# Third attention block of a graph network: off-edge weights of 1/8 made in the softmax instead of by separate products

## What was changed

LEAST is 1/(8*FAR). NADJ now holds FAR = 2**123 off the edges and 0 on them. It is added to the maxima, so that every exponential off the edges is 0 and so is their sum; the logarithm takes the sum plus 2**-40. The share of a place is the larger of NADJ and the inverse sum, and an exponential is raised to at least LEAST before it is multiplied by the share, which gives 1/8 off the edges. The products with NADJ are gone. The blocks of INSIDE are placed anew, heads_out comes four units behind the scores and ahead of INSIDE, all value biases are added ahead of a unit's sums, GpSimd's second sum waits for the next unit's raised maxima, and the last unit is weighed and multiplied in two halves of four heads. ScalarE takes the second half's output out of PSUM before two square roots instead of between them.

```diff
--- before.py
+++ after.py
@@ -34,6 +34,8 @@
 AT_QUERIES = 7
 AHEAD = 3
 NEG = -1000000000.0
+FAR = 2.0 ** 123
+LEAST = 1.0 / H / FAR
 EPS = 1e-05
 SCALE = HD ** -0.5
 R = 4
@@ -43,8 +45,8 @@
 
 UNIT_HEADS = [0, 2, 1, 3, 4, 6, 5, 7]
 LATER_TURNED = {1: 2, 2: 3}
-INSIDE = [[("K", 1), ("Q", 0)], [("K", 2), ("Q", 1)], [("K", 3), ("V", 0)], [("Q", 2), ("Q", 3), ("V", 1)],
-          [("V", 2)], [("V", 3)], [], []]
+INSIDE = [[("K", 1), ("Q", 0)], [("K", 2), ("Q", 1)], [("K", 3), ("Q", 2)], [("Q", 3), ("V", 0)], [("V", 1)],
+          [("V", 2)], [("V", 3)], []]
 INSIDE_BANK = {("K", 1): 0, ("Q", 0): 2, ("K", 2): 1, ("Q", 1): 3, ("K", 3): 0, ("V", 0): 1, ("Q", 2): 2, ("Q", 3): 3,
                ("V", 1): 2, ("V", 2): 3, ("V", 3): 2}
 INSIDE_ORDER = [name for names in INSIDE for name in names]
@@ -220,6 +222,7 @@
         ident = sb("ident", [P, P])
         ones_row = sb("ones_row", [1, P])
         eps = sb("eps", [P, 1])
+        floor = sb("floor", [P, 1])
         st = sb("st", [P, STAT_SLOTS, 8])
         mv = sb("mv", [P, STAT_SLOTS, 2])
         last_st = sb("last_st", [P, 2, 6])
@@ -370,6 +373,8 @@
         log_ready = sem("log_ready")
         inverse_ready = sem("inverse_ready")
         notadj_ready = sem("notadj_ready")
+        floor_set = sem("floor_set")
+        top_raised = sem("top_raised")
         out_stored = sem("out_stored")
 
         block = ctx.enter_context(nc.Block())
@@ -491,6 +496,7 @@
             pool.tensor_copy(ident_16[:, :], ident[:, :]).then_inc(consts, 1)
             pool.memset(ones_row[:, :], 1.0).then_inc(consts, 1)
             pool.memset(eps[:, :], EPS).then_inc(consts, 1)
+            pool.memset(floor[:, :], 2.0 ** -40).then_inc(floor_set, 1)
             def add_counts(g, q, base):
 
                 pool.wait_ge(count_ready, g + 1)
@@ -565,7 +571,7 @@
                 pool.wait_ge(x_ready, NB + b + 1)
                 resid(RB[:, b, :], X[:, b, :], "bo2")
             for b in range(NB):
-                pool.tensor_scalar(NADJ[:, b, :], A_DS[:, b, :], 0.0, 1.0 / H, ALU.is_equal,
+                pool.tensor_scalar(NADJ[:, b, :], A_DS[:, b, :], 0.0, FAR, ALU.is_equal,
                                    ALU.mult).then_inc(notadj_ready, 1)
 
             def add_values(m):
@@ -574,17 +580,16 @@
 
             pool.wait_ge(loads["bv2"], 16)
             for u in range(NU - 1):
-                if 4 <= u < 6:
-                    add_values(u - 2)
+                if u >= 3:
+                    add_values(u - 3)
                 pool.wait_ge(soft_exp, u + 1)
                 if u >= 2:
                     pool.wait_ge(soft_ready, u - 1)
                 e, t = sT[:, u % 4, :, :], sum_tree[:, u % 2, :, :]
                 link(pool.tensor_tensor(t, e[:, 0:4, :], e[:, 4:8, :], ALU.add))
+                pool.wait_ge(top_raised, u + 2)
                 link(pool.tensor_tensor(t[:, 0:2, :], t[:, 0:2, :], t[:, 2:4, :], ALU.add))
                 pool.tensor_tensor(t[:, 0, :], t[:, 0, :], t[:, 1, :], ALU.add).then_inc(soft_sum, 1)
-                if 2 <= u < 4:
-                    add_values(u - 2)
             pool.wait_ge(loads["b22"], 16)
             pool.wait_ge(h_ready, 2 * NB)
             for b in range(NB):
@@ -798,8 +803,11 @@
 
             def invert(u):
 
+                if u == 0:
+                    act.wait_ge(floor_set, 1)
                 act.wait_ge(soft_sum, u + 1)
-                act.activation(sum_tree[:, u % 2, 3, :], sum_tree[:, u % 2, 0, :], ACT.Ln).then_inc(log_ready, 1)
+                act.activation(sum_tree[:, u % 2, 3, :], sum_tree[:, u % 2, 0, :], ACT.Ln,
+                               bias=floor[:, :]).then_inc(log_ready, 1)
                 act.wait_ge(log_ready, u + 1)
                 act.activation(sum_tree[:, u % 2, 3, :], sum_tree[:, u % 2, 3, :], ACT.Exp,
                                scale=-1.0).then_inc(inverse_ready, 1)
@@ -829,9 +837,9 @@
                     take_inside(name)
             invert(NU - 1)
             act.preload_act_table_set("sqrt_and_others")
-            for i in range(2):
+            take_out(1)
+            for _ in range(NB // 2):
                 std()
-                take_out(1, (i,))
             for b in range(NB // 2):
                 act.wait_ge(side_full, 2 + b + 1)
                 act.activation(XT[:, :, b * P:(b + 1) * P], bank[b].rearrange("p (k n) -> p k n", k=NB),
@@ -1280,14 +1288,18 @@
             link(dve.tensor_scalar(cnt_d[:, :], cnt_d[:, :], 1.0, None, ALU.max))
             link(dve.reciprocal(rc[:, 1, :], cnt_d[:, :]))
 
-            def edges_of(u):
-                return A_DS[:, u % NB, u // NB * UN:(u // NB + 1) * UN]
+            def no_edges(u):
+                return NADJ[:, u % NB, u // NB * UN:(u // NB + 1) * UN]
 
 
             def center(u):
                 wait_full(dve, ("ST", u, H // 2 - 1))
                 link(dve.tensor_reduce(top, ring_all[:, :, :].rearrange("p r (i n) -> p n (r i)", n=UN), AX.X,
                                        ALU.max))
+                if u < NB:
+                    dve.wait_ge(notadj_ready, u + 1)
+                dve.tensor_tensor(top, top, no_edges(u), ALU.add).then_inc(top_raised, 1)
+                dve.wait_ge(top_raised, u + 1)
                 if 4 <= u < NU - 1:
                     dve.wait_ge(head_done, H - 1 + u - 3)
                 if u == NU - 1:
@@ -1301,11 +1313,15 @@
 
                 e = sT[:, u % 4, :, :]
                 dve.wait_ge(inverse_ready, u + 1)
-                link(dve.scalar_tensor_tensor(out=share, in0=edges_of(u), scalar=0.0, in1=sum_tree[:, u % 2, 3, :],
-                                              op0=ALU.is_gt, op1=ALU.mult))
-                dve.tensor_tensor(e, e, share.rearrange("p (h n) -> p h n", h=1).broadcast_to([P, H, UN]),
-                                  ALU.mult).then_inc(soft_ready, 1)
-                dve.wait_ge(soft_ready, u + 1)
+                link(dve.tensor_tensor(share, no_edges(u), sum_tree[:, u % 2, 3, :], ALU.max))
+                parts = 2 if u == NU - 1 else 1
+                for i in range(parts):
+                    h = slice(i * H // parts, (i + 1) * H // parts)
+                    dve.scalar_tensor_tensor(out=e[:, h, :], in0=e[:, h, :], scalar=LEAST,
+                                             in1=share.rearrange("p (h n) -> p h n", h=1).broadcast_to(
+                                                 [P, H // parts, UN]),
+                                             op0=ALU.max, op1=ALU.mult).then_inc(soft_ready, 1)
+                dve.wait_ge(soft_ready, u + parts)
 
             for u in range(NU):
                 center(u)
@@ -1635,23 +1651,18 @@
 
                 return bank[2 * half + j // 2][:, j % 2 * UN:(j % 2 + 1) * UN]
 
-            def others_out(u):
-                m, half = u % NB, u // NB
-                pe.wait_ge(values_ready, NB + m + 1)
-                pe.wait_ge(notadj_ready, m + 1)
-                for j in range(H // 2):
-                    nc.tensor.matmul(out_of(j, half), cols(VB, m, j), NADJ[:, m, half * UN:(half + 1) * UN],
-                                     start=(m == 0 and j % 2 == 0), stop=False, skip_group_check=True)
-
             def heads_out(u):
                 m, half = u % NB, u // NB
                 if half == 0:
-                    others_out(u)
+                    pe.wait_ge(values_ready, NB + m + 1)
                 pe.wait_ge(soft_ready, u + 1)
                 for h in range(H):
+                    if u == NU - 1 and h == H // 2:
+                        pe.wait_ge(soft_ready, NU + 1)
                     last = nc.tensor.matmul(out_of(h // 2, half)[h % 2 * HD:(h % 2 + 1) * HD, :],
                                             VB[:, m, h * HD:(h + 1) * HD], sT[:, u % 4, UNIT_HEADS.index(h), :],
-                                            start=False, stop=(m == NB - 1), skip_group_check=True)
+                                            start=(m == 0 and h // 2 % 2 == 0), stop=(m == NB - 1),
+                                            skip_group_check=True)
                     if m == NB - 1 and h % 4 == 3:
                         last.then_inc(out_full, 1)
                 if m < NB - 1:
@@ -1696,20 +1707,17 @@
                 scores(u)
                 if u == 0:
                     wait_emptied(pe, ("X2T", NB - 1))
+                if u >= NB:
+                    heads_out(u - NB)
                 if u == NU - 1:
-                    for later in range(NB + 1, NU):
-                        others_out(later)
+                    heads_out(NB)
                 if u == NU - 1:
                     pe.wait_ge(loads["wo2"], 16)
                     side_product(0)
                 for name in INSIDE[u]:
                     inside(name)
-                if u >= 3:
-                    heads_out(u - 3)
-                if u == NU - 2:
-                    others_out(NB)
             side_product(1)
-            for u in range(NU - 3, NU):
+            for u in range(NB + 1, NU):
```

## The program it belongs to

```python
scores = jnp.einsum('nhd,mhd->nhm', q, k) / np.sqrt(HEAD)
adj = jnp.zeros((N, N), jnp.float32).at[edge_index[0], edge_index[1]].set(1.0)
scores = jnp.where(adj[:, None, :] == 0, -1000000000.0, scores)
attn = jax.nn.softmax(scores, axis=1)
attn_out = jnp.einsum('nhm,mhd->nhd', attn, v).reshape(N, D_OUT)
attn_out = attn_out @ Wo + bo
h1 = _layer_norm(x + attn_out, g1, be1)
ff = jax.nn.relu(h1 @ W1 + b1) @ W2 + b2
return _layer_norm(h1 + ff, g2, be2)
```

## The kernel as it stood

| | us |
|---|---|
| time, median of 3 runs | 474.84 |
| the profiled execution's own time | 475.59 |
| its span in the trace | 473.6 |
| PE busy in the span | 453.5 (96%) |
| DVE busy in the span | 300.5 (63%) |
| first scores of unit 0 begin (L1670) | 277.18 |
| DVE's reduce begins: units 0, 1, 2 | 279.32, 286.75, 294.17 |
| heads_out of units 5 to 7 begins, the output projection behind it begins | 356.01, 361.34 |
| PE busy, 277 to 362 us | all of it |
| DVE busy: 314 to 326, 326 to 338, 338 to 350, 350 to 362 us | 8.84, 10.67, 11.54, 11.73 of 12 each |

### One profiled run, no edit

How to read it: one execution, slowest core, us unless ns; L and a number is a source line. 1 busy time by engine, 2 the same in 40 slices (tenths; PEclk the granted TensorE clock), 3 DMA queues, 4 the chain that set the end, 5 groups by cost and what they waited for, 6 DMA issues and landing times.

```text
span 473.6 us, 7088 instructions
## 1 busy us (share of the span) xinstructions
PE 453.5 (96%) x2289; PEld 284.2 (60%) x2289; DVE 300.5 (63%) x639; ACT 202.4 (43%) x394; POOL 146.1 (31%) x159
## 2 busy tenths in 40 slices
PE   6999999999778999999999899999999999999995
PEld 2533366666647999444444688656755887444443
DVE  6779999998869775569404635858896400664116
ACT  5779967876449772222110245424341331012110
POOL 4299444433451007100001635645420450000000
PEclk9999999999899999999999999999999999999998
DMA  7900000000045006175410000001103100000002
GB/s 254 319 1 1 1 3 0 2 1 2 2 144 215 1 2 221 46 264 180 122 34 0 1 0 1 1 0 39 51 2 110 67 1 0 1 0 0 0 1 89
DMA packets 13602, 25.82 MB, mean 55 GB/s; under 512 B 896, under 2 KB 1280, under 8 KB 13568
## 3 DMA queue, kind: packets, MB, share of 16 engines
q1 hardware_dynamic: 13568, 25.38, 15.7%
HBM read 24.33 MB, written 1.05 MB: 54 GB/s over the span
## 4 chain that ended last, share of the span: by engine, by line
PE 85%; DVE 9%; issue 2%; ACT 2%; DVEq 1%; DMA 0%; SPq 0%
PE ring L1344 26%; PE banks L1545 6%; PE ring L1350 5%; PE banks L1485 4%; PE ring L1383 4%; PE ring L1670 3%; PE banks L1652 3%; PE banks L1643 3%; PE banks L1608 3%; PE banks L1686 3%; PE ring L1686 3%; PE ring L1770 3%; PE banks L1596 2%; DVE HH L919 2%; PE ring L1454 2%; PE ring L1492 2%
## 5 line engine op out<-in xcount | busy, mean ns | idle before, releaser
L1344 PE MATMUL ring<-G,WA 128*128 128x512 f32 x160 | 70.2, 593 | 0.5 <-ACT WA L624 0.5
L1344 PEld LDWEIGHTS ring<-G,WA 128*128 128x128 f32 x160 | 29.8, 190 | 35.5 <-issue 34.4
L499 POOL TENSOR_TENSOR A_SD<-A_SD,HH 128x128 f32 x64 | 31.7, 495 | 49.3 <-ACT HH L691 44.0
L1485 PE MATMUL banks<-RB,WB 128*128 128x128 f32 x256 | 44.6, 299 | 0.0
L638 ACT ACTIVATE sd<-mv,eps 128x1 f32<-128x1 f32 x32 | 9.4, 294 | 80.9 <-DVE mv L1121 78.6
L537 POOL TENSOR_TENSOR RB<-X,vec 128x512 f32<-128x512 f32 x8 | 10.0, 1265 | 99.9 <-DVE X L1143 72.6
L624 ACT ACTIVATE WA<-ring 128x512 f32<-128x512 f32 x42 | 24.2, 591 | 32.1 <-PE ring L1350 32.1
L1147 DVE TENSOR_TENSOR HH<-ring,RB 128x512 f32<-128x512 f32 x10 | 6.9, 691 | 47.5 <-PE ring L1344 42.9
L1485 PEld LDWEIGHTS banks<-RB,WB 128*128 128x128 f32 x256 | 36.2, 202 | 0.0
L1289 DVE TENSOR_REDUCE G<-ring 128x256 f32<-128x2048 f32 x8 | 18.3, 2292 | 24.4 <-PE ring L1670 24.4
L919 DVE TENSOR_REDUCE HH<-banks 128x6 f32<-128x768 f32 x32 | 29.2, 953 | 5.1 <-PE banks L1409 4.9
(11 more groups left out here) (216 smaller groups left out, 958.0 us busy)
## 6 DMA issues: line engine op xcount, KB each, us to landing
WA<-in_wqkv SPq DMA_DIRECT2D x2, 1024.0 KB, 9.0
WB<-in_wo SPq DMA_DIRECT2D x2, 1024.0 KB, 8.1
WC<-in_w SPq DMA_DIRECT2D x2, 1024.0 KB, 7.7
G<-in_w SPq DMA_DIRECT2D x1, 2048.0 KB, 12.8
G<-in_w SPq DMA_DIRECT2D x2, 1024.0 KB, 6.8
WA<-in_xT SPq DMA_DIRECT2D x4, 256.0 KB, 4.6
WA<-in_wqkv SPq DMA_DIRECT2D x4, 256.0 KB, 5.5
vec<-in_g SPq DMA_DIRECT2D x4, 256.0 KB, 8.5
```

The lines of the kernel that those rows point to most:

```text
L499: pool.tensor_tensor(win, win, cnt_g[:, q, :, :], ALU.add).then_inc(group_added, 1)
L1344: last = nc.tensor.matmul(t[:, :], lhs(k), rhs_(k), start=(k == 0), stop=(k == n_k - 1))
L1485: last = nc.tensor.matmul(weights, src_wide[:, slot_, q, :, j], weight_hot[:, slot_, q, :, j], start=False, stop=(j == 1), skip_group_chec ...
```

## Measured

New time over old: 0.988, so faster.

The changed kernel takes 469.7 us (median of four runs, 469.27 to 470.08), the kernel before, with one more run beside it, 475.28 us. The ratio is 0.988, with a 95% interval of 0.985 to 0.991: faster, by 5.6 us.

A forecast was written before the change was run, and what follows sets the result against it. TensorE bounds the old attention, VectorE the new: six units at 7.95 us, the last weighings, four heads and value biases end heads_out near 353 us instead of 361.4, 8.4 us earlier; at most 1 us lost behind; 466.5 us, range 463.5 to 470.5.

The forecast's parts named there:

- TensorE was the bound: Third attention, first scores at 277.2 us to heads_out's end at 361.4: TensorE never rests; removing NADJ products takes out 15.1 us.
- VectorE takes over at 7.95 us a unit: Attention units behind unit 2: TensorE's work falls to about 7.4 us, VectorE's is about 7.95; six units end at 341.9 us.
- the value biases on GpSimd: Units 3 to 6: four biases each delay a small VectorE operation 0.6 us or somewhat less, moving 351.1 to 353 us.
- One operation holding up another: GpSimd's value bias can hold up a small VectorE operation: the share took 1.05 instead of 0.42 us beside one.
- The rest of the sum: Attention's end: last sums about 2.4 us, weighing unit 6 2.75, unit 7 2.9 in halves, until 350; four heads, 351.1 us.
- VectorE's norms of the first two blocks: Tail behind the attention: they end some 6 us behind VectorE's last weighing, about when TensorE turns them; at most 1 us lost.
- The way to the slower side: VectorE's NADJ addition and GpSimd's sums and biases block one another over 2 us in eight units: about 479 us; slower, chance 0.03.

## Afterwards

### Why the prediction was right in kind and too high in gain

The forecast was 466.5 us, in a range of 463.5 to 470.5 us; 469.7 us was measured. By the stage, from the first scores of the third attention to the output projection behind it, the forecast was 8.4 us less and the trace shows 6.8 us less. The measured gain is 2.8 us below the forecast: 1.6 us of that is the stage, and 1.07 us a later start of the stage in the trace after.

The attention goes through eight units. In each, TensorE makes the scores, VectorE takes their maximum over the heads, adds NADJ to it (new), subtracts it, makes a share and multiplies with it (weighing), and TensorE multiplies the result with the values (heads_out). NADJ marks the places off the edges.

The kernel became faster because TensorE, without a pause from the first scores of the third attention to the output projection, lost the products with NADJ (15.1 us busy). With only these left out of the kernel before, the time went from 475.75 to 470.96 us, by 4.8 us and the stage by 5.2; the whole change brought 5.6 us (6.0 against the same 475.75 us) and 6.8 us of the stage.

- **That TensorE was the bound: right.** The stage fell from 84.16 to 77.38 us, and TensorE, never idle in it before, now waits 6.8 us. What lies behind it did not change: 112.3 us in both traces.
- **That VectorE takes over at 7.95 us a unit: right.** Unit 2 took 7.96 us, and with the value biases left out every later unit took 7.95 to 7.97. TensorE has 7.4 to 7.5 us of work a unit; so of the 15.1 us, 6.8 came back as TensorE's waits for VectorE. (The 15.1 us are busy time whose records overlap: by their starts the products took 14.6 us of the stage. Another 1.0 us is spread over the work that stayed, mostly where a group now ends in a wait and its end overlaps with nothing.)
- **The term that was mis-sized: the value biases on GpSimd.** I allowed about 2 us, "0.6 us each or somewhat less since one or two were paid before". They cost 3.64 us: the changed kernel without the four additions of the value bias took 465.22 us, and its stage 73.74 instead of 77.38 us. Two slips are in it. The 0.6 us came from one start, with the bias half a microsecond under way; the new order starts it closer to VectorE's operation, which lasts 0.9 to 1.0 us too long. And the two collisions before were nothing to subtract: VectorE waited 24.4 us for scores then, 1.08 us of it right behind each of the two, and TensorE never waited, so they had cost nothing.
- **One operation holding up another: the mechanism was right.** An operation of VectorE with both inputs in SBUF lasted until shortly after GpSimd's ended (318.62 and 318.33 us), while subtractions from PSUM kept their 2.29 us beside GpSimd's sums. The Trainium skill, "SBUF — State Buffer", section "Who interferes with whom", states that the port pair which the two engines share is an exclusive lock, that a VectorE instruction with two inputs in SBUF contends there with a GpSimd instruction that reads SBUF, and that the order of issue decides who blocks. The trace agrees, both ways: with the addition of NADJ left out VectorE came first, and a bias took 2.00 instead of 1.27 us.
- **The rest of the sum: right.** The last unit's sums took 2.33 us (2.4 expected), weighing unit 6 took 2.78 us (2.75), unit 7 in two halves of four heads 2.82 us (2.9), and TensorE's product for the last four heads 1.1 us. VectorE's norms of the first two blocks of nodes, behind the attention, ended at 360.5 us, before TensorE turned them at 360.9.
- **Not in the sum: the start.** The first scores came 1.07 us later in the trace after. The lag arises in the first layer, near 145 us, in code that the change leaves alone: the granted clock averages 0.66 from 140 to 150 us there and 0.83 before. The traces of the four kernels of the experiments show 0.66 to 1.00 and first scores from 277.21 to 277.79 us, so this is not shown to belong to the change; the clock alone does not order these starts either.

The way to the slower side, VectorE and GpSimd blocking one another for over 2 us a unit in all eight units, fell short: 0.9 to 1.0 us in four units. The 479 us given for it do not follow from the forecast's own terms: 351.1 us and 16 us more are 5.7 us behind the old 361.4, which gives about 480.5 us. GpSimd's second sum begins behind the addition to the maxima and never met it: that addition took 0.42 to 0.43 us in every unit.

The other parts pay for what the new softmax costs. VectorE's addition of NADJ costs 2.9 us of the stage (465.96 us without it). The new places earn about 4 us of time: with the products that make keys, queries and values, heads_out and the value biases put back to their old units the kernel took 473.84 us. TensorE then has about 11 us of work in unit 3 and VectorE waits 5.4 us for scores; some 2.4 of the 6.1 us by which the stage grew are, by an estimate from the rows, a fall of TensorE's granted clock behind its own waits. The halves of the last unit and ScalarE's earlier taking of the output were not tried by themselves; in the kernel before without the products the output projection waited 0.54 us for ScalarE, and in the changed kernel it waits for nothing.

### What to carry to other kernels

When an engine that is busy throughout is relieved, its gain ends where the next engine's sum of work per round begins: compute that period from the trace before spending on the relief. Here 2 us a unit were taken from TensorE and the period stopped 0.5 to 1.4 us above TensorE's work. A collision that was free under the old bound has its full price under the new one, so price each one anew at the start times that the new order gives, and look at small operations that only delay: the four value biases, 1.3 us each on an engine with time to spare, cost two thirds as much as the whole change brought.

### What the runs showed of the hardware beyond that

- The fused maximum and product over 128x2048 float32, both inputs in SBUF, took 2.29 us where no value bias met it, as long as the plain product before (2292 ns); one of the two inputs was one share repeated for all eight heads. The Trainium skill, "Vector Engine (DVE) Microarchitecture Reference", section "Points that are easy to get wrong", says that this form halves the throughput with two SBUF inputs that are not bf16; against the plain product the trace shows no such halving, and the measurement decides.
- The order of arrival decides who pays. VectorE's small operation paid 0.9 us when the bias was first. GpSimd's bias paid 0.7 us when VectorE was first (1.5 us once), and then TensorE waited 0.85 us for the bias and VectorE 0.5 us for TensorE.
- With the changed kernel's work put back to its old units, TensorE's granted clock stood at 0.50, its lower level of 1.2 GHz, from 322 to 324 us, behind a gap of 2.76 us; sixteen records of heads_out took 3.04 instead of 1.95 us. A gap does not settle it: in the kernel before without the products TensorE waited 1.78 and 2.76 us close together, at 329 and 333 us, and its clock stayed at 1.00. What decides between the two stays open.
